# Four of eight chunks of a masked sum in split precision, a ring of three buffers, and a reordered beginning and end

## The diff under test

- `SPLIT` names chunks 0, 2, 4 and 6 in place of 1 and 6, in the seven batches that split; the ring `a_f` has three buffers in place of four. The waits on semaphore counts follow, and the rounded copies and subtractions get places in the lists of ScalarE and VectorE.
- At the beginning, the batch-norm constants no longer wait for the bias loads (`b_in`) or for the first messages; the four copies of the score operands all run on ScalarE, the copy of two tap groups on VectorE; `x_low` of the second batch moves from GpSimd to VectorE.
- At the end, the last chunk's sum comes behind twice three gate products, the norm of the seventh batch is measured a chunk earlier, and the first four transposes of the last batch come ahead of the last three products of the update gate.

```diff
--- before.py
+++ after.py
@@ -44,9 +44,10 @@
 WARM_UP = 22
-ABUF = 4
+ABUF = 3
 KEEP_WARM = 10
-SPLIT = (1, 6)
+SPLIT = (0, 2, 4, 6)
+NS = len(SPLIT)
 
...
@@ -311,8 +318,8 @@
             sp.dma_start(vecs[:], vec).then_inc(v_in, 16)
-            sp.dma_start(bmsg[:], b_msg.partition_broadcast(P)).then_inc(v_in, 16)
-            sp.dma_start(bse[:, 0:3], b_se.partition_broadcast(P)).then_inc(v_in, 16)
+            sp.dma_start(bmsg[:], b_msg.partition_broadcast(P)).then_inc(b_in, 16)
+            sp.dma_start(bse[:, 0:3], b_se.partition_broadcast(P)).then_inc(b_in, 16)
             sp.dma_start(gates[:, N:N + 4 * STEPS4 * P], w_c2[:, 0:4 * STEPS4 * P]).then_inc(w_conv_in, 16)
@@ -397,10 +404,10 @@
                     pe.wait_ge(msg_lo_set, b)
-                    pe.wait_ge(a_lo_set, 2 * b + k - 1)
-                    for w, a in ((msg_hi[p], a_hi), (msg_lo[p], a_hi), (msg_hi[p], a_lo)):
+                    pe.wait_ge(a_lo_set, NS * (b - 1) + k + 1)
+                    for n, (w, a) in enumerate(((msg_hi[p], a_hi), (msg_lo[p], a_hi), (msg_hi[p], a_lo))):
                         for o, r in zip(banks(ps_n), banks(a)):
-                            mm = pe.matmul(o, w[:, k, :], r, start=False, stop=False)
+                            mm = pe.matmul(o, w[:, k, :], r, start=(c == 0 and n == 0), stop=False)
                 else:
@@ -641,11 +648,11 @@
 
-            sum_messages(g, p, NC - 1, False)
+            pe.wait_ge(y_outer_set, B)
+            half_of(ps_c, W_HH + P, x_h, x_l, 0, True, False)
             pe.wait_ge(exp_done, B * NC)
             half_of(ps_s, W_HH, x_h, x_l, 0, True, False)
-            pe.wait_ge(y_outer_set, B)
-            half_of(ps_c, W_HH + P, x_h, x_l, 0, True, False)
+            sum_messages(g, p, NC - 1, False)
             pe.wait_ge(c_lo_set, B)
@@ -660,11 +667,10 @@
                     half_of(ps_c, W_IHC + P, c_h, c_l, 1, False, False)
+                    for k in range(2):
+                        pe.wait_ge(normed[k], B)
+                    turned(0)
                 half_of(ps_c, W_IHN + P, n_h, n_l, h, False, True).then_inc(z_ready, 1)
-            for h in range(2):
-                pe.wait_ge(normed[h], B)
-            pe.wait_ge(r_act, B + 1)
-            turned(0)
             pe.wait_ge(z_act, B)
@@ -674,16 +680,19 @@
             def exps(b, c, first):
-                if not (first and c < ABUF):
+                if c >= ABUF:
                     act.wait_ge(nmp_done, b * NC + c - ABUF + 1)
+                elif not first:
+                    act.wait_ge(nmp_done, (b - 1) * NC + LAST_IN[c] + 1)
                 act.wait_ge(scores_ready, b * NC + c + 1)
...
             def a_high(b, c):
-                if c == SPLIT[1]:
-                    act.wait_ge(nmp_done, b * NC + SPLIT[0] + 1)
+                k = SPLIT.index(c)
+                if k > 0:
+                    act.wait_ge(nmp_done, b * NC + SPLIT[k - 1] + 1)
                 else:
-                    act.wait_ge(nmp_done, (b - 1) * NC + SPLIT[1] + 1)
+                    act.wait_ge(nmp_done, (b - 1) * NC + SPLIT[-1] + 1)
                 act.wait_ge(masked, b * NC + c + 1)
@@ -807,12 +816,11 @@
                 for c in range(NC):
+                    exps(b, c, first)
                     if c == NC - 1 and last:
                         c_full(b, True)
-                    exps(b, c, first)
-                    if c == NC - 1 and last:
                         c_high(b, True)
-                    if c == SPLIT[0] and not first:
+                    if c == 2 and not first:
                         a_high(b, c)
@@ -822,6 +830,7 @@
                         act_hn(b - 1)
+                        a_high(b, c)
                     if c == 4 and not first:
@@ -831,13 +840,15 @@
                                        scale=0.5).then_inc(hn_act, 1)
+                    if c == 4 and not first:
+                        a_high(b, c)
                     if c == 6 and not last:
...
                         ee_high(b + 1, True)
-                    if c == SPLIT[1] and not first:
+                    if c == 6 and not first:
                         a_high(b, c)
@@ -873,14 +884,10 @@
             h_full(0, False, ps_c)
+            act.wait_ge(score_zero, 2)
+            both_operands(0)
+            ee_high(0, False)
             act.wait_ge(w_conv_in, 16)
-            act.copy(w_slots(w_hi, C00, C22 + 1, 3), taps[:, 0:4:3]).then_inc(w_pos_hi_set, 1)
-            act.wait_ge(score_zero, 2)
-            act.wait_ge(aug_ready, 1)
-            for h in range(2):
-                act.copy(score_l[0:KROWS, h * N // 2:(h + 1) * N // 2],
-                         ps_s[2 * h * QUAD:2 * h * QUAD + KROWS, 0:N // 2]).then_inc(operands_set, 1)
-            ee_high(0, False)
             act.activation(w_slots(w_hi, C02, C20 + 1), taps[:, 1:3], ACT.Identity,
@@ -915,7 +922,7 @@
             def a_low(b, c):
-                dve.wait_ge(a_hi_set, 2 * b + SPLIT.index(c) - 1)
+                dve.wait_ge(a_hi_set, NS * (b - 1) + SPLIT.index(c) + 1)
                 dve.tensor_tensor(a_lo[:], a_f[c % ABUF][:], a_hi[:].bitcast(F32),
@@ -1181,6 +1188,7 @@
                 if c == 2:
+                    x_low(dve, b + 1, 1 - p)
                     inner_differences(dve, b)
@@ -1190,11 +1198,11 @@
                     w_sum_low(2)
+                    w_sum_low(3)
                 if c == 5:
...
                     score_rows(b + 1)
-                    w_sum_low(3)
-                if c == SPLIT[1]:
+                if c == 6:
                     msg_low(b + 1, 1 - p)
@@ -1209,14 +1217,19 @@
                     y_outer(b, p)
+                if c == 1:
+                    a_low(b, 0)
                 mask(b, c)
-                if c in SPLIT:
+                if c == 6:
+                    norm_measure(b - 1, (0, NC))
+                if c == 6:
                     a_low(b, c)
...
                     reset_n(b - 1)
+                    a_low(b, c)
                 if c == 3:
@@ -1224,10 +1237,10 @@
                     blend_n(b - 1)
+                    a_low(b, c)
                 if c == 7:
+                    norm_variance(b - 1, (0, NC))
                     c_low(b)
-                    norm_measure(b - 1, (0, NC))
-                    norm_variance(b - 1, (0, NC))
 
@@ -1239,14 +1252,15 @@
                         y_outer(b - 1, 1 - p)
+                    if c == 1:
+                        a_low(b, 0)
                     mask(b, c)
-                    if c == SPLIT[0]:
-                        a_low(b, c)
                     if c == 0:
...
                         reset_n(b - 1)
+                        a_low(b, c)
                     if c == 5:
@@ -1296,9 +1311,8 @@
 
-            dve.wait_ge(v_in, 16 * 3)
+            dve.wait_ge(v_in, 16)
             dve.tensor_scalar(bn_var[:], vecs[:, V1:V2 + 1:V2 - V1], EPS, None, ALU.add).then_inc(bn_eps, 1)
-            messages_and_s(0, False, False, s_only=True)
             dve.wait_ge(bn_rstd, 1)
@@ -1315,17 +1329,17 @@
                               ALU.mult).then_inc(dv_set, 1)
+            dve.wait_ge(b_in, 16 * 2)
+            messages_and_s(0, False, False, s_only=True)
             score_rows(0)
+            dve.wait_ge(w_conv_in, 16)
+            dve.tensor_copy(w_slots(w_hi, C00, C22 + 1, 3), taps[:, 0:4:3]).then_inc(w_pos_hi_set, 1)
             dve.wait_ge(h_f_set, 1)
...
             both_differences(dve, 0)
-            dve.wait_ge(aug_ready, 1)
-            for h in range(2):
-                dve.tensor_copy(score_r[0:KROWS, h * N // 2:(h + 1) * N // 2],
-                                ps_s[(2 * h + 1) * QUAD:(2 * h + 1) * QUAD + KROWS, 0:N // 2]).then_inc(operands_set, 1)
+            rest_of_messages()
             both_differences_low(dve, 0)
-            rest_of_messages()
             corners_low()
@@ -1386,11 +1400,6 @@
 
-            def x_low(n, p):
-                pool.wait_ge(x_hi_set, n + 1)
-                pool.tensor_tensor(x_lo[p][:], x_f[p][:], x_hi[p][:].bitcast(F32),
-                                   ALU.subtract).then_inc(x_lo_set, 1)
-
             def blend(g):
@@ -1400,8 +1409,8 @@
                     h3_low(pool, b)
-                if not last:
-                    x_low(b + 1, 1 - p)
+                if not first and not last:
+                    x_low(pool, b + 1, 1 - p)
                 if not first:
```

More of the change, by code:

```diff
@@ L114, in build @@
         a_lo = sb("a_lo", [P, N], F32R)
-        msg_hi = [sb(f"msg_hi{p}", [P, 2, P], F32R) for p in range(2)]
-        msg_lo = [sb(f"msg_lo{p}", [P, 2, P], F32R) for p in range(2)]
+        msg_hi = [sb(f"msg_hi{p}", [P, NS, P], F32R) for p in range(2)]
+        msg_lo = [sb(f"msg_lo{p}", [P, NS, P], F32R) for p in range(2)]
         ab = sb("ab", [P, 4, T])
@@ L162, in w_slots, with x_low @@
             return slots[:, k0:k1:step]
+        def x_low(eng, n, p):
+            eng.wait_ge(x_hi_set, n + 1)
```

(6 more changed lines are left out.)

## What the kernel has to compute

```python
h = relu(bn(conv1d(xc, conv1_w, 0)))                  # xc: x with features first
h = bn(conv1d(h, conv2_w, 8))                         # 17 taps
x_conv = relu(h + xc) transposed
s = x @ w_se.T + b_se                                 # 3 values per node
dist = |s_n|^2 + |s_m|^2 - 2 s_n.s_m
A = exp(-dist) * mask                                 # 1024 x 1024 per graph
msg = relu(x @ w_msg.T + b_msg)
x_nmp = A @ msg
gi = concat(x_conv, x_nmp) @ w_ih.T + b_ih;  gh = x @ w_hh.T + b_hh
r, z = sigmoid(gi_r + gh_r), sigmoid(gi_z + gh_z)
n = tanh(gi_n + r * gh_n)
out = layernorm(x + (1 - z) * n + z * x)
```

## Baseline

| what | value |
|---|---|
| time, median of 3 runs (range) | 418.71 us (418.61 to 418.97) |
| the profiled execution's own time | 421.15 us |
| span of its profile | 419.4 us |
| TensorE matmul (PE) busy | 402.8 us, 96% |
| VectorE (DVE) busy | 299.1 us, 71% |
| ScalarE (ACT) busy | 221.6 us, 53% |
| GpSimd (POOL) busy | 153.7 us, 37% |
| PE's share of the chain that ended last | 87% |
| VectorE's share of that chain | 9% |
| mean granted TensorE clock, share of full speed | 0.989 |

### One profiled run, no edit

The page is one execution under the profiler, slowest core; times in us unless marked ns, Lnnn a source line. Parts: engine busy times, 40 slices in busy tenths (PEclk is TensorE's granted clock), DMA queues, the critical chain, the costliest instruction groups (busy, mean ns, idle before and its releaser), DMA issues.

```text
span 419.4 us, 6236 instructions
## 1 busy us (share of the span) xinstructions
PE 402.8 (96%) x2146; PEld 318.3 (76%) x2146; DVE 299.1 (71%) x518; ACT 221.6 (53%) x275; POOL 153.7 (37%) x110
## 2 busy tenths in 40 slices
PE   8889999999999999999999999999999999999791
PEld 8858677887787787778877877887777787778480
DVE  5999863879556985579738894569846797374775
ACT  2863665446744584437753477345835376532352
POOL 1024401476044631476024751446214760230102
PEclk9999999999999999999999999999999999999897
DMA  7644152223612344222722145123541226120011
GB/s 235 249 135 157 61 202 101 67 84 116 237 50 100 102 152 151 97 77 78 252 93 100 50 138 212 50 100 100 195 139 66 100 91 206 57 102 0 0 52 50
DMA packets 21825, 48.26 MB, mean 115 GB/s; under 512 B 2353, under 2 KB 11441, under 8 KB 21681
## 3 DMA queue, kind: packets, MB, share of 16 engines
q1 hardware_dynamic: 21808, 48.06, 33.4%
HBM read 43.85 MB, written 4.19 MB: 115 GB/s over the span
## 4 chain that ended last, share of the span: by engine, by line
PE 87%; DVE 9%; issue 2%; ACT 1%; POOL 0%; ACTq 0%; POOLq 0%; DVEq 0%
PE ps_c L433 25%; PE ps_m L377 23%; PE ps_n L407 18%; PE ps_s L389 6%; PE ps_n L403 5%; PE ps_m L501 2%; DVE a_f L914 2%; PE ps_m L547 1%; PE ps_n L605 1%; PE ps_c L377 1%; PE ps_s L377 1%; PE ps_s L508 1%; PE ps_s L501 1%; PE ps_n L377 1%; ACT a_f L680 0%
## 5 line engine op out<-in xcount | busy, mean ns | idle before, releaser
L914 DVE TENSOR_TENSOR a_f<-a_f,adj_ring 128x1024 f32<-128x1024 f32 x64 | 97.8, 1528 | 84.0 <-ACT a_f L680 84.0
L680 ACT ACTIVATE a_f<-ps_s 128x1024 f32<-128x1024 f32 x64 | 65.7, 1027 | 97.7 <-PE ps_s L389 97.2
L407 PE MATMUL ps_n<-a_f,msg 128*128 128x512 f32 x200 | 95.8, 602 | 3.9 <-DVE a_f L914 3.9
L433 PE MATMUL ps_c<-d_hi,w_hi 128*128 128x256 f32 x320 | 89.2, 287 | 0.6 <-DVE w_lo L1153 0.6
L433 PE MATMUL ps_c<-d_lo,w_hi 128*128 128x256 f32 x320 | 88.2, 283 | 0.0
L433 PE MATMUL ps_c<-d_hi,w_lo 128*128 128x256 f32 x320 | 88.0, 283 | 0.0
L433 PEld LDWEIGHTS ps_c<-d_hi,w_hi 128*128 128x128 f32 x320 | 59.3, 189 | 6.3 <-issue 1.6
L433 PEld LDWEIGHTS ps_c<-d_lo,w_hi 128*128 128x128 f32 x320 | 59.3, 188 | 2.2
L433 PEld LDWEIGHTS ps_c<-d_hi,w_lo 128*128 128x128 f32 x320 | 59.5, 189 | 1.1
L407 PEld LDWEIGHTS ps_n<-a_f,msg 128*128 128x128 f32 x200 | 35.7, 192 | 30.3 <-issue 24.5
L389 PE MATMUL ps_s<-score_r,score_l 128*128 128x512 f32 x128 | 56.7, 524 | 0.9 <-DVE score_r L1325 0.9
(11 more groups left out here) (232 smaller groups left out, 769.8 us busy)
## 6 DMA issues: line engine op xcount, KB each, us to landing
adj_ring<-adjT_in SPq DMA_DIRECT2D x64, 512.0 KB, 3.3
x_f<-xT_in SPq DMA_DIRECT2D x8, 512.0 KB, 3.7
x_gate<-xT_in SPq DMA_DIRECT2D x8, 512.0 KB, 4.5
out<-gates SPq DMA_DIRECT2D x32, 128.0 KB, 1.9
gates<-w_c_in SPq DMA_DIRECT2D x1, 1024.0 KB, 5.8
msg<-w_hh_in SPq DMA_DIRECT2D x1, 192.0 KB, 6.4
msg<-w_ih_in SPq DMA_DIRECT2D x1, 192.0 KB, 6.4
x_gate<-w_ih_in SPq DMA_DIRECT2D x1, 192.0 KB, 6.7
```

Source lines behind the costliest of these rows:

```text
L407: mm = pe.matmul(o, msg[p][:, c * P:(c + 1) * P], r, start=(c == 0), stop=(c == NC - 1))
L433: return pe.matmul(ps_c[:, at:at + T], w_at(w_lo if s == 2 else w_hi, k, t), (d_lo if s == 1 else d_hi)[:, d, t:t + T], start=begins, stop ...
L680: act.activation(a_f[c % ABUF][:], ps_s[:], ACT.Exp, scale=-1.0).then_inc(exp_done, 1)
L914: dve.tensor_tensor(a_f[c % ABUF][:], a_f[c % ABUF][:], adj_ring[:, c % SLOTS, :], ALU.mult).then_inc(masked, 1)
```

## Measured

The edit cost 1.7% of the run time.

The changed kernel takes 426.35 us (median of 4 runs, 426.08 to 426.48), the kernel before 418.84 us (median of 4 runs). The ratio is 1.0168, with an interval of 1.0138 to 1.0198: slower by 7.5 us, where 6.9 us less were forecast. The single runs of the kernel before lie in two groups, near 418.8 us at a mean granted clock of 0.993 and near 420.7 us at 0.989, and its profiled execution, 421.15 us, belongs to the second.

What follows compares the result with a forecast made beforehand. The prediction took TensorE to bound the middle of the program. From 418.7 us it took 4.9 us for splits, 1.5 us at the end and 0.5 us at the beginning: 411.8 us, 8 times in 10 between 409.3 and 415.0.

Steps and rivals of the forecast that it cites:

- What bounds the loop: Middle of the program: TensorE sets the time, its rows gapless, its waits a few microseconds, nearly all at the ends.
- The saving of a split chunk: TensorE's sum in seven batches: split chunk 1.37 us against plain 1.72 us; fourteen more split chunks save 4.9 us.
- That the price falls on engines with room: 14 more copies (1.05 us, ScalarE) and subtractions (1.23 us, VectorE) fit engines 53% and 71% busy, if rests come in time.
- The rival reading: Loop, from the experiments, not the forecast: VectorE's longer list is late by its own length; no chance given.
- The smaller ring: Buffers of the sum: should cost nothing, each being reused three chunks later and summed one chunk after its filling.
- The two ends: End: gate products fill the last mask wait, with earlier transposes 1.5 us less; beginning: earlier constants, 0.5 us less.
- The strongest way to a slower kernel: Chunk 0's rest late in every batch, TensorE standing 7 x 2.3 = 16 us, about 428 us; chance of slower 0.06.

## Looking back

### Why the prediction was wrong

The main cause of the slower kernel is that GpSimd and VectorE hold each other's instructions up, in the loop, in an order that the change turned round. With three GpSimd instructions of each batch (its double differences and their rests) cut to 8 columns and all else as changed, the kernel took 406.96 us in place of 426.35 us, and a batch of the loop 47.47 us in place of 50.73 us. With nothing added but a wait that lets VectorE's mask of chunk 6 go first, a batch took 49.48 us.

**What bounds the loop: right for the kernel before, and it did not stay so.** TensorE was busy 48.6 us of 48.6 us there, with about 0.4 us a batch of short stalls hidden between overlapping matmuls. After the change it waits for ScalarE and VectorE in every batch, 13.3 us in all in three recurring waits.

**The saving of a split chunk: right.** A plain chunk takes 1.72 us on the chain, a split one 1.36 us. The saving shows as soon as nobody stands in the way: of the 1.1 us between 48.60 us a batch and the 47.47 us with short work on GpSimd, two chunks give 0.7 us, and the other 0.4 us are two groups of convolution matmuls, at VectorE's additions, that no longer stall (1.31 us in place of 1.49 us, 1.43 us in place of 1.62 to 1.68 us).

**That the price falls on engines with room: here the prediction failed.** It looked at busy shares of 53% and 71% and asked only whether the subtractions themselves come in time. They did, but for 0.29 us a batch at chunk 6, behind the mask that was late already. What the step left out is that a VectorE instruction can lengthen one of GpSimd and the reverse. GpSimd, 37% busy, was not in the sum at all. The new subtraction of chunk 4 stretched a difference of GpSimd from 1.11 to 2.09 us, and GpSimd's next two instructions came late enough to fall on VectorE's small operations for the score rows: one on 24 columns took 1.89 us in place of 0.66 us. That made VectorE late, and its addition to the convolution's sum, which TensorE waits for (5.5 us in all). At chunk 6 GpSimd's 2.39 us subtraction then began 0.26 us ahead of VectorE's mask in place of 0.61 us behind it. The mask took 3.20 us in place of 1.21 us, and the rounded copy, the last exponential and TensorE's transposes behind it came late (6.1 us in all). With chunk 4 plain a batch took 48.50 us.

**The rival reading, that VectorE's list had become too long, falls.** With the subtraction of chunk 2 cut to 8 columns, 1.2 us less of work for VectorE in each batch, a batch took 50.74 us, as before the cut. With VectorE's list whole and GpSimd's work short it took 47.47 us.

**The smaller ring: right, by the trace.** ScalarE's exponentials waited for TensorE's scores (82.1 us in all) and never for a sum to free a buffer, and with short work on GpSimd the ring of three ran at 47.47 us a batch. A ring of four with four split chunks was not tried.

**The two ends: right in direction, too small.** The forecast was 1.5 us at the end and 0.5 us at the beginning. With the ends changed alone and the old splits, the last stretch fell by 4.2 us and the first by 2.6 us, and the kernel took 414.26 us. Of the 4.2 us, 2.0 us are the half clock in the profiled execution of the kernel before: the four matmuls of the last sum took 3.68 us there in place of 1.72 us, at a granted clock of 0.51, after a wait of 2.35 us for the last mask. The prediction read 2.46 us of these matmuls as the wait itself. What is left, 2.3 us, still exceeds the 1.5 us. At the beginning the prediction priced one wait of TensorE, 0.9 us for the score operands, though the chain of the kernel before runs almost wholly through VectorE there, from 9 to 39 us, and the change moves copies of the score operands and some waits off it. A wait of TensorE for a mask (1.6 us, at 29 us) went as well. How the 2.6 us divide was not measured.

**The strongest way to a slower kernel: the wrong one.** It was seen in chunk 0, whose operand might come late. No wait for chunk 0's operand is listed; the loss arose around chunks 4 to 6, and not by a late operand of the sum.

The pieces add up: -3.0 us at the beginning, 6 x 2.13 = +12.8 us in the loop, -4.95 us in the last stretch, +4.9 us of span. Without the 2.0 us of half clock in the kernel before the last stretch counts -3.0 us and the sum is +6.9 us, against 7.5 us between the medians.

What stays open: how the 2.0 us a batch that are left with that one wait (49.48 against 47.47 us) divide. The trace points to the double differences themselves: with the one wait the mask of chunk 6 began 7.73 us after that of chunk 5, with short work on GpSimd 5.70 us, and in between one of VectorE's small operations took 1.90 us in place of 0.17 us. No run takes this away alone. A second wait on GpSimd removed it and made other clashes (49.71 us a batch).

### What to carry to other kernels

Before work is added to VectorE, look at what GpSimd runs at that moment, and who starts first: an engine with a third of its time free can still be late if another one holds it up, and the busy share counts the standing time as work. Where two such instructions race, a semaphore wait on the engine that has time to spare can be worth more than work taken away, but it has to be followed to the next instruction that it now meets. Parts of a change that act in different stretches should be timed one by one: here the ends alone gave about 1.1% (414.26 us against 418.84 us), and the splits hid it. And a row that looks long in one profile should be read with its clock beside it: the last sum of the kernel before looked like a wait and was in part TensorE at half clock.

### What the runs showed of the hardware

- VectorE's product of two SBUF tensors of 128x1024 took 1.21 us alone and 3.20 us when it began 0.26 us behind a GpSimd subtraction of 2.39 us; it ended about one undisturbed duration after GpSimd's end. Size is no protection: a VectorE step of 128x8 took 2.40 us beside such a subtraction (0.17 us otherwise). Nor is a single operand always: a rounding copy of 128x24 with one SBUF input took 1.89 us beside a GpSimd difference (0.17 us otherwise).
- GpSimd stands too: its blend of 128x1024 took 2.38 us, or 3.43 us when VectorE's mask began 0.06 us ahead of it. When the blend began 0.94 us ahead, the mask took 2.53 us.
- VectorE's instructions with an operand in PSUM kept their durations beside GpSimd: the eight statistics of the norm took 1.67 us in the kernel before while GpSimd's `d_lo` ran, and as much in the changed kernel, where they did not meet it. With two waits on GpSimd the addition to the convolution's sum (one operand in PSUM, one in SBUF) ran beside a GpSimd difference and took 1.28 us, as elsewhere.
- In the one execution of the kernel before that was profiled, TensorE stood for 2.35 us, then worked at a granted clock of 0.51 (1.2 GHz) for 3.5 us and at 1.00 (2.4 GHz) after it; four matmuls took 3.68 us at the lower level and 1.72 us at the higher.

The Trainium skill, "SBUF — State Buffer", section "Who interferes with whom", says that a VectorE instruction with two SBUF inputs contends with a GpSimd instruction that reads SBUF, and that an instruction with at most one SBUF input, outside certain fast modes, does not. Its section "SBUF: two separate sides" says that whichever of the two starts first gets the shared ports for its whole length. The traces agree, with the 3.20 us, the 3.43 us and the 1.67 us above; whether the rounding copy of 1.89 us ran in one of those fast modes, no trace here shows. The first section adds that issue order decides who stands, which is what the turned race at chunk 6 shows.
